# Three stages in one block: mixing weights loaded beside the last columns of a forward transform

## The diff under test

The two blocks become one. All large tiles of both stages lie in one hand-placed area of 192 KB in each partition. The weights of chunk 0 and half of those of chunk 1 (12.6 MB) are issued once rows, transposes, sums, differences and squares of the last image are done; the other half of chunk 1 waits until the last image's modes are stored, as those lie in its place. The last image's modes are stored in two parts (rows 0 to 7, then the rest), and chunk 0 of the modes waits for the first part alone. Sum and difference buffers go from 4 to 3 pairs (`NE`). The mixing's loops are written out, and the clearing of PSUM ahead of them goes.

```diff
-            NX, NE = 4, 4
-            XW = [sb(ph, f"fwd_x{i}", [P, 2, CG, W]) for i in range(NX - KEPT)] + x1_kept
-            ED = [[sb(ph, f"fwd_{n}{i}", [P, CG // 2, W]) for n in ("sum", "diff")] for i in range(NE)]
+            KB = 256
+            XW_AT = (34, 64, 80)
+            arena = sb(ph, "arena", [P, 192 * KB])
+            x1_kept = [place(176, 16).rearrange("p (a c w) -> p a c w", a=2, c=CG)]
+            NXF, NE = 4, 3
+            XWF = [place(k, 16).rearrange("p (a c w) -> p a c w", a=2, c=CG) for k in XW_AT] + x1_kept
+            ED = [[place(k, 4).rearrange("p (c w) -> p c w", c=CG // 2) for k in pair]
+                  for pair in ((56, 60), (160, 164), (168, 172))]
+            RS = [place(k, 2) for k in (54, 154, 156, 158)]
+            A = [place(k, 34).rearrange("p (a m c) -> p a m c", a=2, c=C) for k in (0, 120)]
+            XB = place(96, 24)[0:C, :].rearrange("p (r k m) -> p r k m", r=3, k=KX)
+            junk = [place(50, 4).rearrange("p (a w) -> p a w", a=2)]
...
+            wide, mid, low = place(0, 128), place(144, 32), place(128, 16)
```

SyncE, after its loads of the forward stage:

```diff
+                    for ch in range(2 * NCH):
+                        s, cw, j = ch // NCH, ch % NCH, ch % 2
+                        if ch == 0:
+
+                            sp.wait_ge(modes_stored, (B - 1) * 48)
+                            sp.wait_ge(first_stored, 48)
+                            sp.wait_ge(f_row_done, B * NRF)
+                            sp.wait_ge(tr_done, B * NRF)
+                        if ch == 1:
+
+                            sp.wait_ge(modes_stored, B * 48)
+                        if ch >= 2:
+
+                            sp.wait_ge(mixed, 2 * (ch - 1))
+                        pos = cw * MC if s == 0 else KX * M2 - MC - cw * MC
+                        sp.dma_start(XM[j][:, :, :], xm[:, :, pos:pos + MC]).then_inc(w_loaded[j], 16)
```

TensorE, in place of the counted loops:

```diff
+                    for r in range(NRO):
+                        s, h, j = r // (2 * NCH), r % 2, r // 2 % 2
+                        if h == 0:
+                            pe.wait_ge(w_loaded[j], (r // 4 + 1) * 16)
+                            pe.wait_ge(p_loaded[j], (r // 4 + 1) * 32 + 32 * j)
+                        if r == 1:
+                            pe.wait_ge(tr_out, B * NRF)
+                            pe.wait_ge(var_done, B)
+                            pe.wait_ge(col_act, B * len(ON_ACT))
+                            pe.wait_ge(col_dve, B * len(ON_DVE))
+                        if r >= 2:
+
+                            pe.wait_ge(out_act, r - 1)
+                            pe.wait_ge(out_dve, r - 1)
```

ScalarE and VectorE, end of the last image:

```diff
-                    for m in ON_ACT:
-                        copies(B - 1, m)
-                    store(B - 1)
-                    act.wait_ge(modes_stored, B * 48)
+                    copies(B - 1, 0)
+                    store(B - 1, 0, 8, first_stored)
+                    copies(B - 1, 2)
+                    store(B - 1, 8, KX, modes_stored)
+                    act.wait_ge(f_col_done, B * PARTS)
...
+                    dve.wait_ge(col_act, (B - 1) * len(ON_ACT) + 1)
+                    add_mean()
+                    negate(0, 8)
                     for m in ON_DVE:
                         copies(B - 1, m)
-                    finish(B - 1)
```

GpSimd, after its differences:

```diff
+                    pool.wait_ge(f_col_done, (B - 1) * PARTS)
+                    pool.wait_ge(f_row_done, B * NRF)
+                    pool.wait_ge(tr_done, B * NRF)
+                    pool.wait_ge(sums_done, 2 * B * NG)
+                    pool.wait_ge(diff_done, 2 * B * NG)
+                    pool.wait_ge(sq_done, 4 * B * NG)
...
+                    weights(0, 0, C)
+                    weights(1, 0, C // 2)
+                    pool.wait_ge(modes_stored, B * 48)
+                    weights(1, C // 2, C)
+                    for ch in range(2, 2 * NCH):
+
+                        pool.wait_ge(mixed, 2 * (ch - 1))
+                        weights(ch, 0, C)
```

More of the change, by code:

```diff
@@ L770, in program @@
             recip_done = sem("norm2_recip")
-            NR = C // 2
-            NU_ = B * NR // 2
+            NRF = C // 2
+            NU_ = B * NRF // 2
             GP = C // 2
@@ L777, in program, with f_loaded_by @@
             ON_ACT, ON_DVE = (0, 2), (1, 3, 4)
-            def loaded_by(t):
-                return (t // NX + 1) * 32
+            def f_loaded_by(t):
+                return (t // NXF + 1) * 32
             def copied(n):
                 return (n + 1) // 4 if n % 4 == 3 else n + 1 - (n + 1) // 4
-            with nc.Block() as block:
+            MC = 2 * P
+            XF = 2 * CG * W
+            wide, mid, low = place(0, 128), place(144, 32), place(128, 16)
+            WT = [wide[:, i * C * MC:(i + 1) * C * MC].rearrange("p (o m) -> p o m", o=C) for i in range(2)]
@@ new lines, in program @@
+            XM = [mid[:, (1 - i) * 2 * B * MC:(2 - i) * 2 * B * MC].rearrange("p (b m) -> p b m", m=MC) for i in range(2)]
+            YS = [low[:, i * M2 * C:(i + 1) * M2 * C] for i in range(2)]
+            w_loaded = [sem(f"mode_loaded{i}") for i in range(2)]
+            p_loaded = [sem(f"mode_weights{i}") for i in range(2)]
+            y_stored = [sem(f"mode_stored{i}") for i in range(2)]
+            mixed, out_act, out_dve = sem("mode_mixed"), sem("mode_out_act"), sem("mode_out_dve")
+            views = [[a.rearrange("i o x y -> i o (x y)") for a in pair] for pair in ((wr1, wi1), (wr2, wi2))]
@@ new lines, in program @@
+            xm = xd.rearrange("p b r k m -> p (b r) (k m)")
+            NCH = KX * M2 // MC // 2
+            NRO = 4 * NCH
+            T = table(ph, ["irow", "icol"])
+            irow, icol = T["irow"][0], T["icol"][0]
+            NX = NG
+            XW = x1_kept + [wide[:, i * XF:(i + 1) * XF].rearrange("p (a c w) -> p a c w", a=2, c=CG)
+                            for i in range(NX - KEPT)]
+            IN_W0 = KEPT + C * MC // XF
+            YA = [low[:, i * M2 * C:(i + 1) * M2 * C].rearrange("p (k c) -> p k c", c=C) for i in range(2)]
@@ new lines, in program @@
+            YY = [mid[:, i * 2 * M2 * C:(i + 1) * 2 * M2 * C].rearrange("p (o r k) -> p o r k", r=2, k=M2)
+                  for i in range(2)]
+            TS = [sb(ph, f"inv_t{i}", [P, W]) for i in range(2)]
+            tab, y_loaded = sem("inv_tables"), [sem(f"inv_y_loaded{i}") for i in range(2)]
+            loaded = [sem(f"inv_loaded{i}") for i in range(NX)]
+            stored = [sem(f"inv_stored{i}") for i in range(NX)]
+            y_mean, same_done, cross_done, row_done, row_out, col_done, added = (
+                sem("inv_" + n) for n in ("y_mean", "same", "cross", "row", "row_out", "col", "added"))
@@ new lines, in program, with group_at, col_copies, col_views @@
+            NR = C // 2
+            PIECES = 4
+            PC = C // PIECES
+            SAME_AT = {8 + 2 * k: k for k in range(PIECES)}
+            CROSS_AT = {8: (0, 0), 11: (0, 1), 14: (1, 0), 17: (1, 1)}
+            def group_at(n):
+                return (n + NG - KEPT) % NG * CG
+            with nc.Block() as block:
+                def col_copies(m):
+                    if m == 4:
+                        return [(0, 0, 1, 1, 63)]
+                    got = []
+                    for par in range(2):
+                        k = 8 * m + par
+                        got.append((par, 0, 4, 0, k))
+                        if k == 0:
+                            got.append((par, 1, 3, 1, 31 + 2))
+                        else:
+                            got.append((par, 0, 4, 1, 31 + k))
+                    return got
+                def col_views(m, par, first, count, sign, pos):
+                    src = psum[par * C:(par + 1) * C, (6 + m % 2) * 512:(7 + m % 2) * 512] \
+                        .rearrange("p (s g r k) -> p s g r k", s=4, g=2, r=2)[:, first:first + count, sign, :, :]
+                    dst = XB[:, 0:2, pos:pos + 2 * count - 1:2, :].rearrange("p r s k -> p s r k")
+                    return dst, src
@@ L789, in _ @@
                     for n in ("frow", "fcol", "both", "ident"):
-                        sp.dma_start(*T[n]).then_inc(tab, 16)
+                        sp.dma_start(*TF[n]).then_inc(f_tab, 16)
                     for t in range(B * NG):
                         c, g = t // NG, t % NG * CG
[L793 to L797, removed]
+                        if t >= NXF:
+                            sp.wait_ge(sums_done, 2 * (t - NXF + 1))
+                            sp.wait_ge(diff_done, 2 * (t - NXF + 1))
+                            sp.wait_ge(sq_done, 4 * (t - NXF + 1))
@@ new lines, in _ @@
+                        for a in (1, 0):
+                            sp.dma_start(XWF[t % NXF][:, a, :, :].rearrange("p c w -> p (c w)"),
+                                         x1_rows[a * P:(a + 1) * P, c // 2, c % 2, g * W:(g + CG) * W]
+                                         ).then_inc(f_loaded[t % NXF], 16)
+                    for ch in range(2 * NCH):
[11 more added lines that the diff above has]
```

(191 more changed lines are left out.)

224 lines of the change are left out of this document (21 added, 203 removed).

## The program it belongs to

```python
# x: (8, 64, 256, 256) float32; _gn: group norm over 32 groups of channels
def _L1_conv_ref(x, w1_real, w1_imag, w2_real, w2_imag):      # weights (64, 64, 32, 32)
    w1 = jax.lax.complex(w1_real, w1_imag)
    w2 = jax.lax.complex(w2_real, w2_imag)
    x_ft = jnp.fft.rfft2(x)
    top = jnp.einsum('bixy,ioxy->boxy', x_ft[:, :, :m1, :m2], w1)
    bot = jnp.einsum('bixy,ioxy->boxy', x_ft[:, :, -m1:, :m2], w2)
    out_ft = jnp.zeros((b, w1.shape[1], h, wf), dtype=top.dtype)
    out_ft = out_ft.at[:, :, :m1, :m2].set(top)
    out_ft = out_ft.at[:, :, -m1:, :m2].set(bot)
    return jnp.fft.irfft2(out_ft, s=(h, w))

x = x + _L0_conv_ref(_gn(x), ...)
x = x + _L1_conv_ref(_gn(x), w1_real, w1_imag, w2_real, w2_imag)
```

## Baseline

| | before |
|---|---|
| time, median of 3 runs | 2776.42 us (2774.14 to 2779.74) |
| profiled execution, its own time | 2772.05 us |
| its span in the profile | 2770.3 us |
| mean granted TensorE clock | 0.958 of full |
| TensorE busy (matmuls) | 2144.1 us, 77% |
| VectorE busy | 2029.4 us, 73% |
| ScalarE busy | 1397.2 us, 50% |
| GpSimd busy | 973.4 us, 35% |
| read and written in DRAM | 662.14 MB and 293.60 MB |

### Its profile

One profiled execution on the slowest core, in us unless ns is written; L12 is line 12 of the kernel. 1 busy time (PEld: TensorE's weight loads), 2 busy tenths in 40 slices (PEclk: granted clock), 3 DMA queues, 4 the chain that ended last, 5 costly groups with the idle time before them and its releaser, 6 DMA issues. The chain is left out here.

```text
span 2770.3 us, 34834 instructions
## 1 busy us (share of the span) xinstructions
PE 2144.1 (77%) x12978; PEld 1077.7 (39%) x12978; DVE 2029.4 (73%) x2280; ACT 1397.2 (50%) x1754; POOL 973.4 (35%) x555
## 2 busy tenths in 40 slices
PE   0000089999999999996999999937766999888895
PEld 0000033333333334342555555526764555444452
DVE  8999989999999999987988888820002666555453
ACT  1111179898889989886777777710001222111110
POOL 1000035555555555646765656501000222111121
PEclk9999999999999999998999999978988999999997
DMA  9999779999999999978677777569997999999999
GB/s 399 431 431 420 322 231 354 337 344 345 342 346 343 351 335 349 341 267 343 264 272 267 271 267 272 209 213 386 394 389 298 397 417 416 418 418 416 418 417 382
DMA packets 419763, 958.01 MB, mean 346 GB/s; under 512 B 13888, under 2 KB 325744, under 8 KB 375312
## 3 DMA queue, kind: packets, MB, share of 16 engines
q1 hardware_dynamic: 230192, 593.39, 57.1%
q0 software_dynamic: 52176, 201.95, 18.3%
q10 hardware_dynamic: 137232, 160.45, 17.4%
HBM read 662.14 MB, written 293.60 MB: 345 GB/s over the span
## 5 line engine op out<-in xcount | busy, mean ns | idle before, releaser
L472 PE MATMUL psum<-mix_u,wcur 128*64 128x512 f32 x2048 | 879.4, 592 | 0.6 <-issue 0.6
L472 PE MATMUL psum<-mix_v,wcur 128*64 128x512 f32 x2048 | 879.4, 592 | 0.0
L1264 PE MATMUL psum<-tab_irow_icol,inv_t 128*128 128x512 f32 x1024 | 491.2, 603 | 49.2 <-ACT inv_t L1320 48.3
L472 PEld LDWEIGHTS psum<-mix_u,wcur 128*64 128x64 f32 x2048 | 278.3, 136 | 573.9 <-issue 570.5
L1365 DVE TENSOR_TENSOR weights_or_rows<-weights_or_rows,psum 128x1024 f32<-128x1024 f32 x224 | 273.5, 1221 | 190.6 <-PE psum L1264 187.0
L384 POOL COPY mix_v<-mix_u 64x2321 f32<-64x2321 f32 x128 | 387.5, 3028 | 23.9 <-PE psum L472 15.9
L723 DVE SCALAR_TENSOR_TENSOR tiles<-psum,pcur,tiles 128x2048 f32<-128x2048 f32 x128 | 300.6, 2348 | 47.9 <-PE psum L472 47.6
L1122 POOL TENSOR_TENSOR fwd_diff<-fwd_x 128x1024 f32<-128x1024 f32 x96 | 265.3, 2771 | 171.6 <-PE psum L825 126.6
L511 ACT ACTIVATE tiles<-tiles,pcur 128x2048 f32<-128x2048 f32 x128 | 268.1, 2095 | 101.8 <-DVE tiles L730 96.6
L288 DVE BATCH_NORM_STATS2 stats<-tiles 128x6 f32<-128x512 f32 x512 | 305.4, 676 | 13.3 <-DMA tiles<-x 13.2
L730 DVE SCALAR_TENSOR_TENSOR tiles<-tiles 128x2048 f32<-128x2048 f32 x128 | 311.6, 2434 | 4.0
(11 more groups left out here) (195 smaller groups left out, 2697.5 us busy)
## 6 DMA issues: line engine op xcount, KB each, us to landing
mix_u<-x SPq DMA_DIRECT2D x120, 1280.0 KB, 9.5
tiles<-x SPq DMA_DIRECT2D x64, 2048.0 KB, 12.4
x_scratch<-tiles ACTq DMA_DIRECT2D x128, 1024.0 KB, 9.2
weights_or_rows<-x_scratch SPq DMA_DIRECT2D x112, 1024.0 KB, 12.1
out<-weights_or_rows POOLq DMA_DIRECT2D x112, 1024.0 KB, 40.0
fwd_x<-x_scratch SPq DMA_DIRECT2D x96, 1024.0 KB, 6.8
x_tile<-x_scratch SPq DMA_DIRECT2D x46, 1024.0 KB, 9.7
weights_or_rows<-L_conv_w_real POOLq DMA_DIRECT2D x8, 4096.0 KB, 21.4
```

The lines of the kernel that those rows point to most:

```text
L472: last = nc.tensor.matmul(bank(k * 4 + q, 512, C, e * C), wcur[j][:, e, m * C:(m + 1) * C], taps[e][:, r0:r0 + 2, m:m + W], start=(m == 0) ...
L1264: last = nc.tensor.matmul(bank(n % 2 * 2 + a), TS[n % 2][:, a * P:(a + 1) * P], icol, start=True, stop=True)
```

## On the chip

About level: a run takes 0.46% less time than it did.

The changed kernel takes 2764.82 us (median of 5 runs, 2762.71 to 2768.3), the kernel before in the same comparison 2778.3 us (2774.14 to 2780.02). The ratio is 0.9954, 95% interval 0.9939 to 0.9968: faster by about 13 us, where 24 were forecast. The profiled execution took 2763.85 us and its span is 2761.8 us.

What follows compares the result with a forecast made beforehand. Transfer engines, full at 385 GB/s, were taken to bound mixing and inverse stage. Weights 32 us sooner, less 10 for the store, plus 2 for border and PSUM clearing: 24 us gained, 2752 us, 8 in 10 between 2742 and 2764.

Steps and rivals of the forecast that it cites:

- The stream of weights begins about 32 us sooner: Between forward transform and mixing: weights can be issued once the transposes are done, at about 1811 us, about 32 us sooner.
- A gap of some us is possible: In the weight stream: chunk 1's second half waits for the store, the third chunk for the first's products; no exact size.
- The store gives about 10 us back: The last image's store, about 10 us of transfer time, now lies inside the weight stream and takes that off the gain.
- The border and the clearing of PSUM, 2 us: Ahead of mixing: dropping the block border and the clearing of PSUM saves 2 us, an estimate.
- One pair of buffers fewer should cost little: Forward stage: one sum and difference buffer fewer costs little, as GpSimd's subtractions already wait 127 us for TensorE's row products.
- the 5 that I took: Forward stage: assumed to last about 5 us for each of its 128 halves, against GpSimd subtractions of 2.8 us each.
- The strongest way to the other side: Forward stage: fewer buffers or GpSimd meeting VectorE at memory cost 45 us, giving 2797 us; slower had chance 0.05.
- The inverse stage should simply start earlier: Inverse stage, after mixing: it moves the same bytes and only starts earlier; no gain of its own in the sum.
- my 24 us: Whole kernel: the forecast gain, 22 us from the earlier stream less the store, plus 2 us for border and PSUM clearing.

## Review

### Why the prediction was wrong

The forecast was right in direction, but put the gain about 11 us too high: 2752 us with at most 2764, against 2764.8. The main cause of the outcome: the weights did start 31.2 us sooner, but the first mixing product started only 13.0 us sooner, because it waited for a tile of modes, and that opened a hole in the stream. The stretch from the start of the last columns to the last mixing product is meant below by "border and mixing". It took 276.3 us for 292.7 before, 16.4 less; with the hole closed it took 265.2 us, 27.5 less. In the hole the transfer engines were idle for 8 us of 15, and counted by the bytes that moved it cost 11 us. What gain there is has two parts: with all weights held back until the last store had landed, border and mixing still got 9.2 us shorter, and the early weights made the other 7.2 us.

- "The stream of weights begins about 32 us sooner": held. The issue came 0.4 us ahead of the last columns, 31.2 us sooner than before, counted from there.
- "A gap of some us is possible", in words, while the sum took the stream as unbroken: this step failed. The 2.1 MB tile of modes for the first chunk was issued beside 12.6 MB of weights and landed 35.3 us later, so the first product came late. The third chunk's loads may start only behind the first chunk's products. From 1880 to 1895 us the engines were busy 0.45 of the time. With seven eighths of that tile issued together with the weights the hole was gone and the kernel took 2751.4 us, ratio 0.9905; with the last image stored in one part the tile came later still, the engines were idle for 15 us, and it took 2772.3 us, ratio 0.9975.
- "The store gives about 10 us back": mis-sized. Alone, in the kernel before, it had filled the engines for about 10 us at 210 GB/s. Inside the stream the engines kept moving 369 to 418 GB/s, and between 1835.9 and 1852.4 us 1.84 MB of it took 26.5% of their time, 4.4 us (packets, MB, share of the 16 engines):

```profile
q10 hardware_dynamic: 304, 1.84, 26.5%
```

- "The border and the clearing of PSUM, 2 us": not above that, as far as it was measured, but the sum lacked something beside it. In one block with the split store, but with all weights behind the last store, the weights left 1.7 us sooner than before, and yet border and mixing got 9.2 us shorter and the whole time 6.5 us, to 2773.2 us: the modes of the first chunk then load in time that stood empty, worth 4.4 us. So the early weights account for less than half of the 16.4 us as the change stands, 7.2 us, and together with the tile of modes in two parts, which closes the hole, for 18.3 us.
- "One pair of buffers fewer should cost little": a small cost came that the sum didn't have. The forward stage, from its first row product to the last columns, took 544.5 us for 540.1, and 544.6 in the kernel before with that alone changed. I had asked whether GpSimd's subtractions have time to wait, which they have, and not whom they would meet once they come later. In six of the eight images a subtraction already met a VectorE addition of one column, which then took 2.3 us instead of 0.14; with one pair fewer it does so in a seventh image, which costs 2.2 us. Another 1.5 us are row products at half the clock behind it, which two of the five kernels with three pairs don't show; they and the last 0.7 us may be chance. The half of an image lasts 540.1 / 128 = 4.2 us, and not the 5 that I took.
- The strongest way to the other side, 0.35 us more in each of the 128 halves, 45 us in all: it didn't come. GpSimd's subtractions took 2.7 us each, as before, and the whole stage grew by 4.4 us.
- "The inverse stage should simply start earlier": held; from the last mixing product to the end it took 664.8 us for 666.3.

So 16.4 - 4.4 + 1.5 = 13.5 us. That this is the difference of the medians to the tenth is luck, as each term is from one execution. Where the stream stayed whole, border and mixing gave 27.5 us, near the 31.2 - 4.4 = 26.8 us of an earlier start less the store at its measured size. That my 24 us lay near it too is in part luck: the store was put too high, and the tile of modes that may load sooner wasn't in the sum.

Why 2.1 MB take 35 us is seen in the packets by queue, from the changed kernel's view of the transfers between 1852.4 and 1871.2 us (packets, MB, share of the 16 engines):

```profile
q0 software_dynamic: 1526, 6.06, 80.8%
q1 hardware_dynamic: 1524, 1.54, 23.1%
```

Queue 0 carries the weights, queue 1 the modes. They get as many packets as each other, 1526 and 1524, but a packet of weights has 4.0 KB and one of modes 1.0 KB. So the modes move at a quarter of the weights' pace, and a tile of 2.1 MB isn't there until some 8 MB of weights have passed beside it; between its issue and its landing 10.2 MB did. The Trainium skill, page "DMA: Bandwidth & Descriptors", section "Queues, rings and completion order", says that each transfer engine goes round the queues packet by packet; this trace agrees (1526 to 1524).

### What to carry to other kernels

When a load is moved into an idle stretch, list all that the first consumer needs, and issue the smallest of it first: a tile of 2.1 MB in packets of 1.0 KB, issued beside a big stream in packets of 4.0 KB, took 35.3 us to land here. Then follow the chain one turn further: in a ring of two buffers, a late first product holds up the load after next, and the hole appears some 60 us behind the place that was changed. And an engine that is off the path can still come onto it when its work is shifted in time, through the memory access that it shares with another: one such meeting more cost 2.2 us here.

### What the runs showed of the hardware

- A store of 2.1 MB from 64 partitions to DRAM filled all 16 engines when alone (share 1.01) at 210 GB/s. Mixed with loads, the engines moved 369 to 418 GB/s, and 1.84 MB of the store took 4.4 us of their time. A store placed beside loads was far cheaper than its duration alone says.
- Two queues got the same number of packets over 18.8 us (1526 and 1524), and so bytes in the ratio of their packets, 6.06 to 1.54 MB.
- The same VectorE instruction on 64 x 1 elements took 0.14 us alone and 2.33 us when it met a GpSimd subtraction. The kernel before has six such meetings, and those with one pair of buffers fewer have seven.
- In the hole the engines were busy 0.45 of the time but moved 99 GB/s, a quarter of the 390 GB/s of the full stream: a busy share puts such a hole at less (8 us) than its bytes do (11 us), and the time followed the bytes.
- Profiled executions of kernels that are alike up to the forward stage reached its first row product at 1271.2 to 1281.4 us. Such a spread ahead of the change is as large as the effects looked for, so stretches were compared, not spans.
